# Splitting row maxima inside the fp32 word, in an attention and feed-forward kernel

## The diff under test

The maximum is no longer negated and split by three operations. The upper half of the fp32 word, read as bf16, is the first part, where it stands. One VectorE subtraction, word minus upper half, is written as bf16 into the lower half of the same word and is the second part. The transposes read these words, and the constant rows hold -1 in place of 1, in an order that fits. The tiles `m_rest` and `m_parts` and two semaphores go. Apart from that the two products `scale_a` and `scale_b`, of one column each, become `tensor_scalar` with the weight mean as its scalar operand.

```diff
-AT_MAX_SPLIT = ((4, 5, 6), (12, 13, 14))
+AT_MAX_SPLIT = (4, 12)
...
-        m_rest = sb("m_rest", [P, 2, 2 * HP, 2])
-        m_parts = sb("m_parts", [P, 2, 2 * HP, 2, 2], BF16)
+        m_words = mx[:].rearrange("p b h e -> p (b h e)").bitcast(BF16).rearrange("p (b h r) -> p b h r", b=2, r=2)
...
                     last = nc.tensor.transpose(misc_bf[0:HP * MROWS, P * k:P * k + P],
-                                               m_parts[:, b, HP * k:HP * k + HP].rearrange("p h r e -> p (h r e)"),
+                                               m_words[:, b, 2 * HP * k:2 * HP * (k + 1)].rearrange("p h r -> p (h r)"),
                                                ident[:, :])
...
-                    for b1 in range(2):
-
-                        if not live(i + 1) or u not in AT_MAX_SPLIT[b1]:
-                            continue
-                        n, part = 2 * (i + 1) + b1 + 1, AT_MAX_SPLIT[b1].index(u)
-                        if part == 0:
-                            dve.wait_ge(S["max_done"], UNITS * (i + 1) + 8 * (b1 + 1))
-                            nc.vector.tensor_scalar(m_parts[:, b1, :, 0, :], mx[:, b1], -1.0, 0.0, ALU.mult, ALU.add
-                                                    ).then_inc(S["max_negated"], 1)
-                        if part == 1:
-                            dve.wait_ge(S["max_negated"], n)
-                            nc.vector.tensor_tensor(m_rest[:, b1], mx[:, b1], m_parts[:, b1, :, 0, :], ALU.add
-                                                    ).then_inc(S["max_rest_done"], 1)
-                        if part == 2:
-                            dve.wait_ge(S["max_rest_done"], n)
-                            nc.vector.tensor_scalar(m_parts[:, b1, :, 1, :], m_rest[:, b1], -1.0, 0.0, ALU.mult, ALU.add
-                                                    ).then_inc(S["max_split"], 1)
+                    if u in AT_MAX_SPLIT and live(i + 1):
+                        b1 = AT_MAX_SPLIT.index(u)
+                        dve.wait_ge(S["max_done"], UNITS * (i + 1) + 8 * (b1 + 1))
+                        nc.vector.tensor_tensor(m_words[:, b1, :, 0], mx[:, b1].rearrange("p h e -> p (h e)"),
+                                                m_words[:, b1, :, 1], ALU.subtract).then_inc(S["max_split"], 1)
...
-                        nc.vector.tensor_tensor(scale_a[:, i - 3, :], f_step[:, :], w_means[:, 0:1], ALU.mult)
-
-                        nc.vector.tensor_tensor(scale_b[:, i - 3, :], f_step[:, :], w_means[:, 1:2], ALU.mult)
+                        for k, scale in enumerate((scale_a, scale_b)):
+                            nc.vector.tensor_scalar(scale[:, i - 3, :], f_step[:, :], w_means[:, k:k + 1], 1.0,
+                                                    ALU.mult, ALU.mult)
...
-    ones_rows = np.zeros((2, 2, 2, T), np.float32)
+    minus_rows = np.zeros((2, 2, 2, T), np.float32)
     for e in range(2):
-        ones_rows[:, e, e] = 1.0
+        minus_rows[e, :, e] = -1.0
```

More of the change, by code:

```diff
@@ L114, in positive, with xattn_ffn @@
     return not isinstance(count, int) or count > 0
-def xattn_ffn(nc, x, ctx_in, qk_in, vo_in, w1_t, w2_t, w3_t, rotation_in, ident_in, ones_rows_in, out):
+def xattn_ffn(nc, x, ctx_in, qk_in, vo_in, w1_t, w2_t, w3_t, rotation_in, ident_in, minus_rows_in, out):
     ctx = ExitStack()
@@ L189, in xattn_ffn @@
         names = """consts_ready kx_cleared vx_cleared vx_ready qk_loaded vo_loaded table_loaded ident_loaded
-        ones_loaded w_loaded w_tail_cleared w_summed w_totalled w_mean_ready w_scale_ready w_rounded w_clipped
+        minus_loaded w_loaded w_tail_cleared w_summed w_totalled w_mean_ready w_scale_ready w_rounded w_clipped
         w_ready bo_ready bo_folded x_first x_next x_rest stats_raw stats_ready eps_added rstd_ready shift_ready
         xn_ready qk_ready qk_biased swapped sin_done rotated part1_done rest1_done part2_done part3_done parts_stored
-        s1_ready max_done max_negated max_rest_done max_split mt_ready mt_copied m_stored s2_ready exp_done v_ready
+        s1_ready max_done max_split mt_ready mt_copied m_stored s2_ready exp_done v_ready
         v_copied pv_done o_copied den_gathered rden_done rden_stored rden_loaded o_normed wo_ready x1_done g_raw
@@ L252, in _ @@
             sp.dma_start(kx[ROWS:ROWS + MROWS].rearrange("r s b h e t -> r (s b h) (e t)"),
-                         ones_rows_in.unsqueeze(1).broadcast_to([MROWS, SLOTS * 2 * HP, 2 * T])
-                         ).then_inc(S["ones_loaded"], 16)
+                         minus_rows_in.unsqueeze(1).broadcast_to([MROWS, SLOTS * 2 * HP, 2 * T])
+                         ).then_inc(S["minus_loaded"], 16)
             def store_maxima(pair, b):
@@ L568, in step @@
                     pe.wait_ge(S["kx_cleared"], 3)
-                    pe.wait_ge(S["ones_loaded"], 16)
+                    pe.wait_ge(S["minus_loaded"], 16)
                 if at(i, SETUP_STEP):
@@ L886 @@
         "rotation": np.stack([cos_t, sin_t], axis=1), "ident": np.eye(P).astype(bf),
-        "ones_rows": ones_rows.reshape(MROWS, 2 * T).astype(bf),
+        "minus_rows": minus_rows.reshape(MROWS, 2 * T).astype(bf),
     }
```

## The computation

```python
def _L0_xattn_ref(x, c, Wq, bq, Wk, bk, Wv, bv, Wo, bo):     # 32 sequences, 64 channels, 256 positions, 8 heads of 8
    q = split_heads(_proj(x, Wq, bq)); k = split_heads(_proj(c, Wk, bk)); v = split_heads(_proj(c, Wv, bv))
    q = _apply_rotary(q_emb, q); k = _apply_rotary(k_emb, k)
    scores = jnp.einsum('bhtc,bhsc->bhts', q, k) / math.sqrt(K_CH)
    p_attn = jax.nn.softmax(scores, axis=-1)
    out = jnp.einsum('bhts,bhsc->bhtc', p_attn, v)
    ...
    return _proj(out, Wo, bo)

def _L0_ffn_ref(x, w1, w2, w3):      # act_quant: scale = 127 / max|x| of the row; weight_quant: to -1, 0, 1 times mean|w|
    h = jax.nn.silu(bitlinear(x, w1)) * bitlinear(x, w3)
    return bitlinear(h, w2)

x = x + _L0_xattn_ref(_layernorm(x, axis=-1), ctx_2048, ...)
x = x + _L0_ffn_ref(_layernorm(x, axis=-1), ...)
```

## Where the time went without the edit

| | |
|---|---|
| time, median of 3 runs | 385.69 us (384.16 to 386.16) |
| span of the profiled execution | 384.5 us |
| TensorE matmul busy | 305.4 us (79%) |
| VectorE busy | 312.4 us (81%) |
| ScalarE busy | 231.2 us (60%) |
| GpSimd busy | 217.7 us (57%) |
| row maxima (line 721), 256 reductions | 168.9 us, 678 ns each |
| HBM traffic | 24.35 MB read, 15.20 MB written, 103 GB/s |

### Its profile

The page is one execution under the profiler, slowest core; times in us unless marked ns, Lnnn a source line. Parts: engine busy times, 40 slices in busy tenths (PEclk is TensorE's granted clock), DMA queues, the critical chain, the costliest instruction groups (busy, mean ns, idle before and its releaser), DMA issues. The chain is left out here.

```text
span 384.5 us, 8405 instructions
## 1 busy us (share of the span) xinstructions
PE 305.4 (79%) x2404; PEld 145.1 (38%) x2404; DVE 312.4 (81%) x717; ACT 231.2 (60%) x499; POOL 217.7 (57%) x287
## 2 busy tenths in 40 slices
PE   2046687899989888898888989897979871799984
PEld 1032243354433443343343444343424330465552
DVE  4257979998899999999999999997859226689991
ACT  2110165687677676767767776775847862477761
POOL 6939947556585574858556585854112225255551
PEclk9999589999999999999999999999989997689995
DMA  8982652436356363535646363544611110001111
GB/s 282 270 193 85 138 139 85 100 88 129 102 114 163 92 161 95 126 108 106 161 92 151 102 126 109 106 132 98 137 36 34 34 31 29 2 28 54 41 44 55
DMA packets 68461, 40.13 MB, mean 104 GB/s; under 512 B 8372, under 2 KB 65748, under 8 KB 68436
## 3 DMA queue, kind: packets, MB, share of 16 engines
q1 hardware_dynamic: 66196, 37.21, 39.0%
q10 hardware_dynamic: 2240, 2.62, 2.7%
HBM read 24.35 MB, written 15.20 MB: 103 GB/s over the span
## 5 line engine op out<-in xcount | busy, mean ns | idle before, releaser
L721 DVE TENSOR_REDUCE mx<-psum 128x2 f32<-128x512 f32 x256 | 168.9, 678 | 15.5 <-PE psum L598 14.5
L453 ACT ACTIVATE probs<-psum 128x512 f32<-128x512 f32 x256 | 143.3, 597 | 48.3 <-PE psum L585 47.9
L598 PE MATMUL psum<-kx,qx 96*128 96x512 bf16 x256 | 100.6, 399 | 10.3 <-DMA kx<-k_scr 5.8
L585 PE MATMUL psum<-qx,kx 100*128 100x256 bf16 x512 | 99.1, 277 | 3.0 <-ACT probs L453 1.5
L551 PE MATMUL psum<-probs,vx 128*32 128x256 f32 x1024 | 81.6, 393 | 0.7 <-ACT o_raw L460 0.7
L585 PEld LDWEIGHTS psum<-qx,kx 100*128 100x128 bf16 x512 | 39.0, 98 | 63.6 <-ACT probs L453 27.7
L390 POOL TENSOR_TENSOR o_norm<-o_raw,r_den 128x512 f32<-128x512 f32 x16 | 20.3, 1270 | 33.2 <-DMA r_den<-r_scr 33.1
L551 PEld LDWEIGHTS psum<-probs,vx 128*32 128x32 f32 x1024 | 20.5, 108 | 39.2 <-issue 36.9
L598 PEld LDWEIGHTS psum<-kx,qx 96*128 96x128 bf16 x256 | 25.2, 99 | 23.7 <-DVE mx L721 12.1
L488 ACT COPY m_rows<-psum 16x256 bf16<-16x256 bf16 x32 | 11.6, 361 | 37.2 <-PE psum L560 37.2
L346 POOL TENSOR_SCALAR var_eps<-mean_var 128x1 f32<-128x1 f32 x16 | 3.1, 191 | 54.5 <-DVE mean_var L733 34.0
(11 more groups left out here) (80 smaller groups left out, 459.5 us busy)
## 6 DMA issues: line engine op xcount, KB each, us to landing
qx<-q_scr SPq DMA_DIRECT2D x16, 384.0 KB, 4.4
kx<-k_scr SPq DMA_DIRECT2D x32, 192.0 KB, 5.1
r_den<-r_scr SPq DMA_DIRECT2D x16, 256.0 KB
q_scr<-parts SPq DMA_DIRECT2D x16, 192.0 KB, 2.1
k_scr<-parts SPq DMA_DIRECT2D x16, 192.0 KB, 2.2
ctx_t<-in_ctx SPq DMA_DIRECT2D x16, 128.0 KB, 2.1
q_scr<-parts SPq DMA_DIRECT2D x16, 128.0 KB, 2.1
k_scr<-parts SPq DMA_DIRECT2D x16, 128.0 KB, 2.1
```

The costliest lines, as they stand in the source:

```text
L453: nc.scalar.activation(probs[:, (2 * s + b) % SLOTS, hp, e].rearrange("p k t -> p (k t)"), psum[:, S2 + u % 2, :], ACT.Exp, scale=float(HC ...
L585: last = mm(psum[:, S2 + u % 2, T * k:T * k + T], kx[0:ROWS + MROWS, s, b, hp, e, P * k:P * k + P], qx[0:ROWS + MROWS, s, b, hp, :], start ...
L598: mm(psum[:, S1 + (s + d + v) % 3, :], qx[0:ROWS, slot, b1, hp1, P * k1:P * k1 + P], kx[0:ROWS, slot, b1, hp1].rearrange("r e t -> r (e t) ...
L721: nc.vector.tensor_reduce(mx[:, b, HP * k + hp, :], psum[:, S1 + (s + d + v) % 3, :].rearrange("p (e t) -> p e t", e=2), axis=AX.X, op=ALU ...
```

## Timing with the edit

The edit saved 1.5% of the run time.

The changed kernel takes 380.22 us (378.64 to 384.54), the kernel before 385.71 us (384.16 to 386.16): a ratio of 0.985, with a 95% interval of 0.981 to 0.988. The profiled span went from 384.5 to 378.2 us.

What follows compares the result with a forecast made beforehand. VectorE was taken as busiest (38.43 of 40 us), with TensorE close behind and waiting for its split; 6.3 to 9.8 of 90 us saved over about 225 us gives 16 to 25 us, likeliest 21: 364 us, range 354 to 375.

Steps and rivals of the forecast that it cites:

- VectorE loses 12 to 15 of 90 us: Split on VectorE: two of three operations go, 12.2 us less; the first scale product loses up to about 3 us.
- The transposes' wait for the split goes: TensorE's transposes of the row maxima: idle 6.4 of 90 us, 6.3 of them for the last split operation.
- The end of that wait alone gives back 6.3 of 90 us: TensorE's transposes: the split ends two reductions earlier, the transposes come at the old place, so 6.3 us return.
- TensorE's idle share, 9.8 of 90 us, as the upper end: Stretch of successive pairs: TensorE idles 4.34 of 40 us, or 9.8 of 90, the most it can follow VectorE.
- The start gains nothing, and the steps of the long stretch gain alike: Gain of 7 to 11% over about 225 us; the start, the drain and the feed-forward end gain nothing.
- VectorE, busiest at 96%, as the engine that sets the step: Stretch of successive pairs: VectorE is busiest, 38.43 of 40 us, with TensorE close behind at 35.66.
- The strongest way to slower, subtractions of 2.5 us each: VectorE's subtraction: 2.5 us each in place of the three's 1.76 us, giving about 406 us; chance of slower 0.04.
- The rival that TensorE's own stream was the limit: Changed kernel, both DMAs early: TensorE, busy 36.5 of 40 us, keeps the step at 16.2 to 16.5 us.
- The rival that VectorE's new wait for the denominators is what costs: VectorE's reciprocal, changed kernel: moving the gather of den_cols alone gives 366 to 374 us, r_den alone 376 to 381 us.

## Afterwards

### Why the prediction was wrong

The change was to give 21 us, to 364 us, and gave 5.5 (385.71 to 380.22 us). The main cause: behind the wait that it removed, others ended almost as late, and they close a loop of DMAs that the change does not touch. In 160 us of steps TensorE waited 11.3 us for the split before the change and nothing after; its wait for `o_norm`, the attention output normalized by GpSimd, rose from 2.5 to 9.5 us, and its wait for the load of `kx` from next to nothing to 5.4 us. GpSimd in turn waits for the load of the reciprocal denominators `r_den`, 33 us in either kernel over the whole execution; SyncE issues this load last in a block, behind the loads of `qx` and `kx`, and these stand behind stores that follow GpSimd's previous `o_norm`. A step of the pipeline fell only from 16.86 to 16.54 us.

For the changed kernel a run shows the loop as a limit: with the load of `r_den` issued from ScalarE's queue, ahead of the block, and the work the same, it took 371.56 us. For the kernel before it is less sharp: with its split untouched, that load and the gather of the denominators moved together took it from 385.61 to 377.81 us.

The loop of `r_den` alone does not explain the missing 16 us. With both DMAs moved in both kernels the change was worth 3.2 us (377.81 to 374.64 us). With the store and the load of half the row maxima moved as well, it was worth some 11 us, from 0.987 to 0.958 of the kernel before, with intervals of 0.981 to 0.993 and 0.943 to 0.973. So several limits stood close together, and even the loosest of these settings gave about half of the forecast.

- *VectorE loses 12 to 15 of 90 us: right.* The split went from 19.3 to 6.9 us in 90, 12.4 us against the 12.2 forecast; one subtraction takes 628 ns, near the 648 ns assumed. The scale products fell from 915 ns together (768 and 147) to about 400 ns, and not by the 3 us in 90 at the upper end. Per step VectorE's busy time fell from about 16.35 to 14.06 us, which is 12.2 in 90 us of old steps, the lower end.
- *The transposes' wait for the split goes: right.* It went from 6.4 us in 90 to nothing.
- *The end of that wait alone gives back 6.3 of 90 us: here it failed.* The forecast took the wait as time that returns. TensorE arrived earlier at two other places and stood there instead: in the same 90 us 6.4 us before the output projection (1.6 us before the change) and 3.8 us before the score matmuls (0.1 us). Its busy time stayed at 144.6 of 160 us, and a step gained 0.32 us, 1.7 in 90.
- *TensorE's idle share, 9.8 of 90 us, as the upper end: not a time that VectorE alone could free.* The 33 us of `o_norm` waiting for `r_den` stood on the page and did not enter the sum. GpSimd was busy for 65% of the steps, but its wait is where a loop of 16 to 17.6 us closes, from step to step.
- *The start gains nothing, and the steps of the long stretch gain alike: right in the first, not in the second.* At 56 us the changed kernel was 0.8 us ahead, at its first `o_norm`, at 92 us, 3.5 us, where no load of `r_den` has closed the loop yet; the ten steps after that gave only 3.2 us together.
- *VectorE, busiest at 96%, as the engine that sets the step: not shown by its share.* With the two DMAs early and the old split it was busy 156.4 of 160 us, as before, but at a step of 16.16 us in place of 16.86. The Trainium skill (Perfetto Trace Analysis, "Identifying the Most-Contended Engine") says to optimize the engine with the highest occupancy first. Here that brought little: with 12% of VectorE's busy time taken out of the steps, the kernel became 1.5% faster.
- *The strongest way to slower, subtractions of 2.5 us each: did not come.* The longest takes 1.34 us.

The rival that TensorE's own stream was the limit fell: the load of `r_den` moved alone shortened the ten steps from 165.4 to 160.7 us with the same matmuls. The rival that VectorE's new wait for the denominators is what costs has nothing for it: with their gather moved alone the wait fell from 15.6 to 11.3 us in 160 and the kernel took 382.03 us, and with the gather moved beside `r_den` the wait fell from 8.4 to 2.6 us and the kernel took 374.64 in place of 371.56 us. What stands behind the loop of `r_den` is seen, not isolated: a wait of SyncE for the maxima's store, 3.6 us in one step, ahead of the loads of `qx` and `kx`. With that opened as well, steps of 15.25 us were reached over 61 us of one execution, but not held. In the changed kernels with `r_den` early the granted TensorE clock also fell to between 0.67 and 0.88 in some windows of 10 us, which no run here takes apart from the waits. Why the loop itself became 0.3 us a step shorter by the change was not tried.

### What to carry to other kernels

An engine that is busy 97% of a step need not set the step: its busy time can hold waiting, and a loop of another kind can give it just that much time. A wait on the busiest engine's path is worth its length only if nothing else ends close behind it. So before pricing its work, look for the largest wait of any engine for a DMA, follow it back through the issuing queue until the loop closes, and add up the pieces: if they make a whole step, that is a bound. Then look for the next one; here the first, once open, gave back 0.47 of 16.54 us a step. A load that is ready early should not stand in a queue behind loads that wait for this step's work.

### What the runs showed of the hardware

**A load moved to another queue gained by its earlier issue.** In the changed kernel SyncE issued `r_den` at 201.69 us, behind `kx` (200.39), and `o_norm` waited 1.70 us for it. Moved to ScalarE's queue it was issued at 197.16 us, ahead of `kx` (199.03), and the next `o_norm` did not wait; the kernel became 8.7 us faster. The gather of the denominators, moved to the same queue, was issued at 206.76 us, still behind such a block (203.52 to 205.80), and the kernel gained nothing. With a load of 8 KB of row maxima moved there as well, ScalarE issued it at 177.08 us, behind `kx` and `r_den`, and TensorE stood 2.15 us for it, until 183.67 us. With `r_den` moved, the median landing of `kx` between 190 and 225 us is 5.5 us, and 5.2 us without. The Trainium skill (DMA: Bandwidth & Descriptors, "Issuing engines are not separate DMA queues") says that DMAs from all engines run on the same 16 DMA engines, whoever starts them. The landing of `kx`, no sooner with `r_den` on another queue, agrees with that, but no run here isolates it.

**The small operations on VectorE wait for GpSimd.** The subtraction takes 169 ns at least, 1335 ns at most. VectorE's timeline of the changed kernel, and GpSimd's beneath it:

```profile
200.08 1.23 DVE L742 TENSOR_TENSOR mx<-mx 128x16 bf16<-128x16 f32 x1
...
224.84 0.17 DVE L742 TENSOR_TENSOR mx<-mx 128x16 bf16<-128x16 f32 x1
```

```profile
200.00 1.27 POOL L371 TENSOR_TENSOR qk_cos<-qk_lin,rotation 128x512 f32<-128x512 f32 x1
...
224.82 0.67 POOL L394 TENSOR_SCALAR parts<-qk_rest 128x512 bf16<-128x512 f32 x1
```

The first ends at 201.31 us, just behind the GpSimd operation that began ahead of it (201.27 us). The second, which begins within 0.02 us of GpSimd's, goes through in 0.17 us. All 22 of the 32 subtractions that take more than 0.2 us end 0.02 to 0.04 us behind the end of a GpSimd operation that was running when they began. The Trainium skill (SBUF — State Buffer, "Who interferes with whom") says that a `tensor_tensor` with both inputs in SBUF contends with GpSimd's reads, and that the order of issue decides who blocks; the first pair and the 22 agree with it. In the kernel before, the split's three operations took 50.4 us over the whole execution; their shortest take 0.16 us, and all 55 of the 96 that take more than 0.25 us end within 0.04 us of the end of a GpSimd operation running when they began. At 0.16 us each the 96 would take 15 us, so by this estimate some 35 us of the split's busy time was waiting, and the price of a small operation here was mostly that of the moment at which it came.
